# A decoder layer: self-attention by pairs of heads with the rotary halves in separate banks, cross-attention and mixture as one pipeline over token tiles

### Which function is being tuned?

```python
x = x + attn(layernorm(x), w_qkv, w_out)             # 16 heads of 128, rotary over 128, causal
x = x + xattn(layernorm(x), ctx, ctx, q_w, k_w, w)   # 16 query heads, 4 key heads of 16, causal
x = x + ffn(layernorm(x), A, B, Wr, br)              # 8 experts of rank 64, one chosen per token

# attn
q = q * cos + rotate_half(q) * sin                   # rotate_half: (-x2, x1); the same for k
attn = softmax(where(causal, q k^T / sqrt(128), -inf))
out = (attn v) w_out
# xattn: rms norms of q and k with weights, rotary over 16, softmax over 64 keys, (attn v) w.T
# ffn
probs = softmax(x Wr^T + br); e = argmax(probs); weight = max(probs)
h = einsum('nd,erd->ner', x, A); y = einsum('ner,eor->neo', h, B) / 64
out = y[e] * weight
```

### Which lines change?

The diff rewrites the whole kernel. These are its parts:

- Self-attention has 16 units written out, each a pair of heads on one chunk. The last two pairs are done chunk by chunk (`ORDER`).
- Each of four banks holds one rotary half of q or k for both heads. The copies into `swapped` are gone. GpSimd makes two results of four products, and each score is the sum of two matmuls over 64 partitions, the two heads on different partitions and in different banks.
- Values, output and softmax of a pair are handled with single wider instructions. Weights have two buffers.
- Cross-attention and mixture are one loop of 11 steps over the token tiles; step s works on tile s + 1 (scores), s (softmax and values), s - 1 (output, norm), s - 2 (routing, first expert product) and s - 3 (second expert product). The sums of the softmax come from a column of ones beside the values. The gate multiplies the inner values with tokens on the partitions, and these are then transposed; the matmuls that made a mask are gone.

```diff
+ORDER = [(p, c) for p in range(PAIRS - 2) for c in range(2)] + [(p, c) for c in range(2) for p in (PAIRS - 2, PAIRS - 1)]
...
-            def rope_add(it, u):
-                h, n = u % 2, it * 4 + u
-                for i in range(2):
-                    pool.wait_ge(qk_sin[i], n + 1)
-                    if i == 0:
-                        if needed(n - 1):
-                            pool.wait_ge(scores_done, n - 1)
-                    pool.tensor_tensor(qk[h][i][:, :], cos_t[i][:, :], sin_t[i][:, :], ALU.add).then_inc(qk_roped[i], 1)
...
+            def rope_add(n, w):
+                pool.wait_ge(turned_done[2 * w + 1], n + 1)
+                if w == 0 and n:
+                    pool.wait_ge(scores_done, n)
+                pool.tensor_tensor(roped[2 * w][:, :], turned[w][0][:, :], turned[w][2][:, :], ALU.subtract).then_inc(roped_done[2 * w], 1)
+                pool.tensor_tensor(roped[2 * w + 1][:, :], turned[w][3][:, :], turned[w][1][:, :], ALU.add).then_inc(roped_done[2 * w + 1], 1)
...
-            def swap(it, u):
-                n = it * 4 + u
-                for i, bk in enumerate((BQ, BK)):
-                    act.wait_ge(qk_done[i], n + 1)
-                    if needed(n):
-                        act.wait_ge(qk_sin[i], n)
-                    act.activation(swapped[i][0:S, :], bk[S:P, :], ACT.Copy)
-                    act.activation(swapped[i][S:P, :], bk[0:S, :], ACT.Copy).then_inc(qk_swapped[i], 1)
...
+            def project_qk(n):
+                p, c = ORDER[n]
+                if n < 2:
+                    pe.wait_ge(xT_hi_done, 2 * n + 2)
+                pe.wait_ge(wqk_hi_done, p + 1)
+                for i in range(4):
+                    w, f = i // 2, i % 2
+                    if n:
+                        pe.wait_ge(turned_done[i], n)
+                    if i < 2 and n >= 2:
+                        pe.wait_ge(ao_lo_done[i], n - 1)
                     for j, (a, b) in enumerate(split3):
+                        if j == 1 and n < 2 and i == 0:
+                            pe.wait_ge(xT_lo_done, 2 * n + 2)
+                        if j == 2 and i == 0:
+                            pe.wait_ge(wqk_lo_done, p + 1)
                         for k in range(KC):
+                            mm = pe.matmul(bank[i][:, :], wqk[a][p % 2][:, k, w, f, :], xT[b][:, k, c * CN:(c + 1) * CN],
                                            start=(j == 0 and k == 0), stop=(j == 2 and k == KC - 1))
                     mm.then_inc(qk_done[i], 1)
...
-            def scores(it, u):
-                h, n = (u - 1) % 2, it * 4 + u - 1
-                pe.wait_ge(qk_roped[1], n + 1)
-                if needed(n):
-                    pe.wait_ge(mask_done, n)
-                for p in range(CT // 2):
-                    for e in range(2):
-                        for a in range(2):
-                            toks = slice((4 * p + 2 * a + e) * S, (4 * p + 2 * a + e + 1) * S)
-                            mm = pe.matmul(BS[a * S:(a + 1) * S, (2 * p + e) * S:(2 * p + e + 1) * S], qk[h][0][:, toks], qk[h][1][:, toks],
-                                           start=True, stop=True)
-                mm.then_inc(scores_done, 1)
...
+            def scores(n):
+                pe.wait_ge(roped_done[3], n + 1)
+                if n:
+                    pe.wait_ge(probsT_done, n)
+                else:
+                    pe.wait_ge(xT_lo_done, TILES // 2)
+                if 1 <= n <= len(PREP):
+                    pe.wait_ge(prep_copied, n)
+                    if n - 1 in SPLIT:
+                        pe.wait_ge(prep_low_done, n - SPLIT[0])
+                for g in range(CT):
+                    for part in range(2):
+                        for a in range(2):
+                            b = 4 * (g // 2) + 2 * a + g % 2
+                            for h in range(2):
+                                rows = slice(h * S, (h + 1) * S)
+                                mm = pe.matmul(bank[4 + h][a * S:(a + 1) * S, g * S:(g + 1) * S], roped[part][rows, b * S:(b + 1) * S],
+                                               roped[2 + part][rows, b * S:(b + 1) * S], start=(part == 0), stop=(part == 1), skip_group_check=True)
+                mm.then_inc(scores_done, 1)
...
+            def cross_scores(t):
+                pe.wait_ge(xqT_copied, t // 2 + 1)
+                if t:
+                    pe.wait_ge(xsub_done, t)
+                for r in range(2):
+                    pe.matmul(bank[r][:, :], identb[:, :], xmaskb[:, :].unsqueeze(1).to_broadcast([P, XH // 2, S]),
+                              start=True, stop=False, skip_group_check=True)
                 for k in range(KC):
+                    for b in range(2):
+                        for r in range(2):
+                            rows = slice(r * S, (r + 1) * S)
+                            mm = pe.matmul(bank[r][b * S:(b + 1) * S, k * D:(k + 1) * D], qT_t[t // 2 % 2][rows, t % 2, k, b * S:(b + 1) * S],
+                                           kblk[rows, k, 2 * t + b, :, :], start=False, stop=True, skip_group_check=True)
                 mm.then_inc(xsc_done, 1)
...
-            def masks(c):
-                pe.wait_ge(chosen_done, c + 1)
-                for i, m in enumerate(M_ORDER):
-                    if c == 0 and i == 2:
-                        pe.wait_ge(x2_done, TILES)
-                    if c == 0 and i == 3:
-                        pe.wait_ge(fmask_copied, 1)
-                    if c == 1 and i == 2:
-                        pe.wait_ge(final_done, 2)
-                    if c == 1 and i == 3:
-                        pe.wait_ge(fmask_copied, EM + 1)
-                    for t in range(CT):
-                        sel = chosen[:, t * E * R + m * P:t * E * R + (m + 1) * P]
-                        mm = pe.matmul(bank[MASK_BANKS[c][i]][:, t * P:(t + 1) * P], sel, identb[:, :], start=True, stop=True)
-                    mm.then_inc(fmask_done, 1)
...
+            pe.wait_ge(xn_done, 1)
+            transpose_tokens(0)
+            transpose_tokens(1)
+            for n in range(UNITS):
+                project_qk(n)
+                if n:
+                    transpose_probs(n - 1)
                 else:
...
+                    transpose_tokens(3)
+                if 1 <= n <= len(PREP):
+                    prepare(n - 1)
+                project_v(n)
+                if n:
+                    attend(n - 1)
+                scores(n)
+                if n:
+                    project_out(n - 1)
+            pe.wait_ge(mask_done, UNITS)
             queries(0)
...
+            for s in STEPS:
+                if tile(s + 1):
+                    cross_scores(s + 1)
+                if tile(s):
+                    pe.wait_ge(xexp_done, s + 1)
+                    if s == 0:
+                        pe.wait_ge(ao_lo_done[0], UNITS)
+                        pe.wait_ge(ao_lo_done[1], UNITS)
+                    if s >= 2:
+                        pe.wait_ge(fT_hi_done, s - 1)
+                    if s in (2, 3):
+                        pe.wait_ge(xqT_copied, s + 1)
+                    for m in range(XH // 2):
+                        i = pe.transpose(bank[2 + m // 4][:, m % 4 * P:(m % 4 + 1) * P], xsc_t[s % 2][:, 2 * m:2 * m + 2, :].rearrange("p h n -> p (h n)"), ident)
+                    i.then_inc(xpT_ps_done, 1)
+                if tile(s - 1):
+                    pe.wait_ge(xaoT_copied, s)
+                    for r in range(2):
+                        i = pe.matmul(bank[4][:, 0:D], xaoT[:, r, :], wxoT[:, r, :], start=(r == 0), stop=(r == 1))
+                    i.then_inc(xproj_done, 1)
+                if tile(s - 3):
+                    t = s - 3
+                    pe.wait_ge(hm_done, t + 1)
+                    if t:
+                        pe.wait_ge(final_done, t)
+                    for m in range(EM):
+                        i = pe.transpose(bank[7][:, m * P:(m + 1) * P], hm[:, 2 * m:2 * m + 2, :].rearrange("p e r -> p (e r)"), ident)
+                    i.then_inc(hmT_ps_done, 1)
+                if tile(s):
+                    pe.wait_ge(xpT_copied, s + 1)
+                    if s:
+                        pe.wait_ge(x2_done, s)
+                    for m in range(XH // 2):
+                        r, k = m // 4, m % 4 // 2
+                        for b in range(2):
+                            i = pe.matmul(bank[4][b * S:(b + 1) * S, m * XV:(m + 1) * XV], xpT[:, m, b * S:(b + 1) * S],
+                                          vblk[:, 2 * s + b, 2 * k + r, :], start=True, stop=True)
+                    i.then_inc(xav_done, 1)
+                if s in (1, 2):
+                    queries(s + 1)
+                if tile(s - 2):
+                    t = s - 2
+                    pe.wait_ge(fT_copied, t + 1)
+                    pe.wait_ge(xaoT_copied, min(t + 2, TILES))
+                    for k in range(KC):
```

(169 more changed lines are left out.)

1311 lines of the change are left out of this document (476 added, 835 removed).

### Where does the old version spend its time?

One profiled execution on the slowest core, in us unless ns is written; L12 is line 12 of the kernel. 1 busy time (PEld: TensorE's weight loads), 2 busy tenths in 40 slices (PEclk: granted clock), 3 DMA queues, 4 the chain that ended last, 5 costly groups with the idle time before them and its releaser, 6 DMA issues.

```text
span 359.8 us, 7850 instructions
## 1 busy us (share of the span) xinstructions
PE 331.3 (92%) x2702; PEld 274.1 (76%) x2702; DVE 254.3 (71%) x520; ACT 248.4 (69%) x635; POOL 203.6 (57%) x185
## 2 busy tenths in 40 slices
PE   0888999999999999999999999999778889979896
PEld 0676878998889988999889998889762344566886
DVE  5999876756658556675666855667489998857744
ACT  1567798897797797888789779777524567646540
POOL 9756983765574476377457556558214887842100
PEclk9999999999999999999999999999989999989899
DMA  7780020110002002012000200042400000000002
GB/s 219 180 205 3 30 89 2 30 59 28 0 29 87 0 29 87 0 29 66 22 0 29 87 0 31 1 49 28 44 0 2 0 3 3 0 2 2 0 29 89
DMA packets 22051, 14.33 MB, mean 40 GB/s; under 512 B 10632, under 2 KB 22032, under 8 KB 22032
## 3 DMA queue, kind: packets, MB, share of 16 engines
q1 hardware_dynamic: 22032, 14.08, 15.2%
HBM read 11.98 MB, written 1.05 MB: 36 GB/s over the span
## 4 chain that ended last, share of the span: by engine, by line
PE 69%; DVE 16%; ACT 5%; issue 4%; POOL 3%; DMA 1%; SPq 0%; ACTq 0%; POOLq 0%; DVEq 0%
PE bank L788 21%; PE bank L836 11%; PE bank L852 11%; PE bank L822 7%; PE bank L801 5%; PE bank L974 3%; PE bank L811 3%; PE bank L1008 2%; DVE xn L1107 2%; DVE fhm_lo L1373 2%; POOL xprobs L554 2%; DVE sin_t L1164 1%; DVE xsc L1316 1%; PE bank L947 1%; DMA xr<-in_x 1%
## 5 line engine op out<-in xcount | busy, mean ns | idle before, releaser
L475 POOL TENSOR_TENSOR qk<-cos_t,sin_t 128x512 f32<-128x512 f32 x64 | 82.3, 1286 | 79.3 <-DVE sin_t L1164 79.3
L1162 DVE TENSOR_TENSOR cos_t<-bank,cst 128x512 f32<-128x512 f32 x64 | 43.9, 686 | 37.3 <-ACT swapped L625 37.2
L633 ACT ACTIVATE expd<-masked,nmax 128x64 f32<-128x64 f32 x128 | 43.1, 337 | 13.3 <-DVE nmax L1175 12.9
L624 ACT ACTIVATE swapped<-bank 64x512 f32<-64x512 f32 x64 | 38.1, 595 | 16.3 <-PE bank L788 15.6
L1164 DVE TENSOR_TENSOR sin_t<-swapped,cst 128x512 f32<-128x512 f32 x64 | 47.8, 747 | 0.0
L788 PE MATMUL bank<-xT_hi,wqk_hi 128*128 128x512 f32 x128 | 43.5, 421 | 0.9 <-ACT xT_hi L602 0.7
L1195 DVE TENSOR_TENSOR ao_lo<-bank,ao_hi 128x512 fp32r<-128x512 f32 x32 | 22.1, 691 | 27.4 <-ACT ao_hi L657 27.4
L788 PE MATMUL bank<-xT_lo,wqk_hi 128*128 128x512 f32 x128 | 40.5, 398 | 0.0
L788 PE MATMUL bank<-xT_hi,wqk_lo 128*128 128x512 f32 x128 | 40.1, 395 | 0.0
L822 PE MATMUL bank<-probsT,vals 128*128 128x128 f32 x256 | 35.1, 281 | 3.7 <-ACT probsT L645 2.0
L625 ACT ACTIVATE swapped<-bank 64x512 f32<-64x512 f32 x64 | 37.8, 590 | 0.8
(11 more groups left out here) (152 smaller groups left out, 776.5 us busy)
## 6 DMA issues: line engine op xcount, KB each, us to landing
w_st<-in_L_attn_w_qkv SPq DMA_DIRECT2D x24, 256.0 KB, 3.2
wo_st<-in_L_attn_w_out SPq DMA_DIRECT2D x8, 256.0 KB, 2.7
xr<-in_x SPq DMA_DIRECT2D x4, 256.0 KB, 3.6
kblk<-kT SPq DMA_DIRECT2D x16, 64.0 KB, 3.2
out<-xn SPq DMA_DIRECT2D x8, 128.0 KB, 1.8
cx<-in_ctx SPq DMA_DIRECT2D x3, 256.0 KB, 6.8
xn<-in_L_ffn_A SPq DMA_DIRECT2D x1, 512.0 KB, 4.0
xn<-in_L_ffn_B SPq DMA_DIRECT2D x2, 256.0 KB, 5.1
```

What stands on the lines that cost most here:

```text
L475: pool.tensor_tensor(qk[h][i][:, :], cos_t[i][:, :], sin_t[i][:, :], ALU.add).then_inc(qk_roped[i], 1)
L624: act.activation(swapped[i][0:S, :], bk[S:P, :], ACT.Copy)
L633: i = act.activation(expd[h][:, t, :], masked[h][:, t, :], ACT.Exp, bias=nmax[h][:, t:t + 1], scale=1.0, accum_out=rsum[h][:, t:t + 1])
L1162: dve.tensor_tensor(cos_t[i][:, :].rearrange("p (b n) -> p b n", n=S), bk[:, :].rearrange("p (b n) -> p b n", n=S), cos.unsqueeze(1).to_br ...
```

### How long did it take before?

| | |
|---|---|
| time, median of 3 (lowest to highest) | 359.76 us (359.52 to 361.97) |
| the profiled execution's time | 361.6 us |
| its span | 359.8 us |
| TensorE (PE) busy | 331.3 us, 92% |
| VectorE (DVE) busy | 254.3 us, 71% |
| ScalarE (ACT) busy | 248.4 us, 69% |
| GpSimd (POOL) busy | 203.6 us, 57% |
| PE's share of the chain that ended last | 69% |
| DVE's share of it | 16% |

### What was predicted before the run?

The prediction took TensorE to bound self-attention and VectorE to be tightest in the second stage. It summed 360 + 10 (scores) + 4 (loop) - 6 (early queries) = 368 and took 367 us, range 350 to 383.

### Faster or slower?

Run time went up by 2.0%.

The changed kernel took 367.75 us (median of 4, 366.02 to 369.59) beside 360.73 us for the kernel before on the same chip: a ratio of 1.0195, 95% interval 1.0129 to 1.0261. It is slower by about 2%.

The account below looks back on a forecast made before the run.

Parts of the forecast that it names:

- 1,024 records take 30 us: 10 us more: Self-attention scores on TensorE: twice the matmuls at 29 ns a record take 30 us instead of 20, adding 10 us.
- counter-case: Score matmuls of two heads run side by side: self-attention scores cost nothing more, cross-attention's halve, 350 us; any faster result 0.30.
- The last two pairs by chunk let the first queries start early, which saves perhaps 6 us: End of self-attention: doing the last two pairs by chunk starts the first queries early, saving perhaps 6 us.
- 94 us: Second stage, the loop over token tiles: five full steps at 10.5 us and six others at 7 us, 4 us more.
- tightest engine: Second stage: VectorE is tightest, 24.02 of 25 us busy before; estimated 9.5 us a tile in the new loop.
- five full steps: Loop over the tiles: five steps at some 10.5 us each, beside six of filling and draining at 7 us.
- the copies that went were off the path: Self-attention: TensorE is busy all of a 15 us window, ScalarE 11.92, so removing the swap copies saves no time.

### Why the forecast time was right and its sum was not

The forecast was 367 us and the kernel took 367.75, beside 360.73 us before. The time came out by luck, from errors of opposite sign. The forecast added 10 us for scores, took off 6 us for an earlier start of the queries, and added 4 us for the loop over the tiles. The profiles show -5.7 us up to the last value projection, +9.1 us at the handover between the stages, and +4.4 us in the rest; some 1.4 us of the first two is attention work that only moved from before the last value projection to behind it.

**The main cause of the slower kernel is the order of work at the handover from self-attention to the loop over the tiles: 25.7 us from the end of the last value projection to the end of the last output projection, where the kernel before needs 16.6 us.** Three instructions stand too early in in-order queues: the first query copy ahead of the last exponentials, the first cross-attention exponential ahead of the copy of the last transposed probabilities, and the second pair of query transposes ahead of the last product with the values. With only these three put back behind the attention's own work the kernel took 360.52 us, a ratio to the kernel before of 0.9999 (0.9970 to 1.0028), and the same stretch 17.8 us: the whole loss was gone. Which share belongs to each of the three is open, since only the query transposes were also moved by themselves.

**A part of that loss is TensorE's clock, and it hangs on the same waits.** In the changed kernel TensorE was busy 1.62 of 4 us and then 2.04 of 6 us, and its granted clock stood at 0.52 and 0.56 from 258 to 273 us, close to the lower of its two levels, 1.2 GHz against 2.4. There the last product with the values took 3.62 us instead of 1.95 and the last output projection 4.44 us instead of 2.92. With idle matmuls filled into the two gaps and the order left as it was, the clock stayed at 1.00 there, those two took 1.95 and 2.96 us, and the kernel 364.52 us, 3.2 us less. The intervals of the two ratios to the kernel before overlap (1.0103 to 1.0201 and 1.0129 to 1.0261), so the size of this gain is uncertain; in the profiles the projection was done 3.7 us earlier. The two effects are not simply added: with the second queries alone moved back the product began 2.2 us earlier, but both pieces ran at half clock for longer, and the kernel took 367.2 us, 0.5 us less than unmoved, which is within the noise. With that move and the fillers it took 362.98 us, and with all three moves and fillers 359.6 us.

**The step that failed first: "1,024 records take 30 us: 10 us more" for the scores.** It took the pace of other small matmuls, 29 ns a record, as the least possible. That pace is right for 64-partition matmuls that follow each other on the same partitions: with the scores issued head by head a unit's 64 records took 1.84 us (29 ns each) and the kernel 379.44 us, 11.7 us more than the changed one. In the changed kernel neighbours alternate between the two halves of the partitions and write different banks, and 64 records take 1.09 us, 17 ns each. Before, the 32 records of the same scores took 1.24 us. So the scores became 0.15 us a unit cheaper, 2.4 us in all. The forecast's own counter-case, that the two heads run side by side, fits this, and the cross-attention's scores did halve (from 17.3 us in records to 9.6); it was wrong in what the kernel would gain, 350 us. Whether it is the other partitions or the other bank of the neighbour that counts no run shows. The Trainium skill, page "TensorE: Matmul & The Clock Gate", section "Part 3: Packing small matmuls — row/col tiling", says that matmuls on different tiles of the array run concurrently. The trace agrees, with 17 ns beside 29.

Of the other 3.3 us up to the last value projection some 1.4 us are work that now stands behind it (8 records of the product with the values and half a unit's scores). The remaining 1.9 us are in the steady units: one of the kernel before took 14.92 us from one value projection's end to the next (237.97 to 252.89), one of the kernel after 14.66 us (232.56 to 247.22); over 16 units that is 4.2 us, which includes the scores' 2.4. No run isolates the cause of these 1.9 us.

**The step that failed second: "The last two pairs by chunk let the first queries start early, which saves perhaps 6 us".** The queries did start early: the first scores of the cross-attention ran at 255 us, ahead of the last product. But the end of the stage is set by the last unit's chain (mask, 16 records of exponentials, reciprocal, its product with them, transposes, copy, product with the values, its high and low parts, output projection), which for two heads at once is longer than for one, and the early query work was queued ahead of parts of it. The early start of work that nothing waited for saved nothing, and its places in the queues cost 7.2 us (367.75 against 360.52). What the order of the last pairs is worth by itself no run tested.

**The loop: right in size, partly wrong in what bounds it.** The forecast had 94 us for it against 90 and it took 94.7 against 90.3. A full step took 9.66 us (its product with the values starts at 312.64, 322.29 and 331.96 us) and not 10.5, and VectorE is not its tightest engine: from 299 to 338 us, about four steps, TensorE was busy 35.8 of 39 us and VectorE 28.3, so 7.0 us a step and not the estimated 9.5. The forecast also counted five full steps where the loop has four (steps 3 to 6). By its own count the six steps of filling and draining took more than its 7 us each: 94.7 less five times 9.66 is 46.4 us, 7.7 each, partly at a low clock (0.69 from 280 to 289 us, 0.66 from 352 us on). In the profiled execution with the three moves, where the clock stayed at 1.00 to 338 us, the same part took 91.3 us (264.7 to 356.0), 1.0 us more than before. So most of the loop's extra 4.4 us looks like clock too. That rests on two single profiles, the slowest of four executions beside the fastest of ten, so it is not shown.

**Right: the copies that went were off the path.** ScalarE's busy time fell from 248.4 to 158.8 us and TensorE's only from 331.3 to 329.0. TensorE was busy in 180.00 of 180 us of self-attention after the change, and 179.69 before, so the 90 us on ScalarE bought no time there.

### What carries over to other kernels?

Where one stage hands over to the next, write down for each in-order queue what the last unit of the old stage still needs, and put the new stage's first work behind it; work that starts early is a gain only if nothing on the old stage's last chain stands behind it. A wait of TensorE there costs twice, once as a wait and once as the lower clock for the matmuls after it, so a reorder that removes only part of the gap may show nothing, as the 0.5 us of the moved queries. Matmuls over 64 partitions should be issued so that neighbours alternate between the two halves and write different banks: here the order of issue alone was worth 11.7 us, with both alternations together.

### What did the runs show of the hardware that was not expected?

- 64 x 64 fp32 matmuls of 64 columns took 17 ns a record when neighbours alternated between the two halves of the partitions and between two banks (64 in 1.09 us), and 29 ns when they kept to one head and only the halves of the output rows alternated (64 in 1.84 us). Over 128 partitions, with the output rows alternating too, it was 39 ns (16 in 0.62 us).
- TensorE's granted clock was down (0.52 from 258 us) after TensorE had been busy for 1.62 of 4 us, with no idle time longer than 2.3 us by then. In the run with three moves, with 2.20 of 4 us busy in the same window and idle times of at most 1.56 us, it stayed at 1.00. The moment of the fall isn't fixed by this alone: with the second queries moved back TensorE was also busy for 1.62 of 4 us, and the 4 transposes that followed still took 0.66 us, as at full speed, where they took 1.12 us in the changed kernel. The clock of that run was 0.75 from 258 to 264 us.
- Holding the clock up in one place moved the fall to a later one in some profiles: with the fillers alone it was 1.00 from 258 to 273 us, where it had been 0.52 to 0.56, and 0.76 from 273 to 280 us, where it had been 0.91.
